# A 128 by 128 transpose moved from TensorE to VectorE in a fused conditioning and LoRA kernel

**Profiler page.** How to read it: one execution, slowest core, us unless ns; L and a number is a source line. 1 busy time by engine, 2 the same in 40 slices (tenths; PEclk the granted TensorE clock), 3 DMA queues, 4 the chain that set the end, 5 groups by cost and what they waited for, 6 DMA issues and landing times.

```text
span 497.6 us, 8605 instructions
## 1 busy us (share of the span) xinstructions
PE 490.4 (99%) x2792; PEld 481.7 (97%) x2792; DVE 362.7 (73%) x771; ACT 380.6 (76%) x740; POOL 123.5 (25%) x111
## 2 busy tenths in 40 slices
PE   7999999999999999999999999999999999999997
PEld 6989999999999999999999999999999999999997
DVE  4978777778787777777787777787877777777653
ACT  4888878887778787788787788877787877887620
POOL 2033213333113332023331133331133320233120
PEclk9999999999999999999999999999999999999999
DMA  8912121121121221221221211211212212211112
GB/s 308 369 43 77 54 84 68 59 87 61 67 84 42 84 84 42 84 84 42 84 82 44 84 73 54 84 52 74 84 44 82 84 42 84 84 42 43 45 42 84
DMA packets 11249, 40.07 MB, mean 81 GB/s; under 512 B 1250, under 2 KB 1634, under 8 KB 11234
## 3 DMA queue, kind: packets, MB, share of 16 engines
q1 hardware_dynamic: 11090, 39.36, 20.9%
q10 hardware_dynamic: 144, 0.52, 0.3%
HBM read 23.10 MB, written 16.78 MB: 80 GB/s over the span
## 4 chain that ended last, share of the span: by engine, by line
PE 92%; DMA 3%; SPq 1%; DVE 1%; ACT 1%; issue 0%
PE acc L593 77%; PE acc L625 9%; PE mixed L613 5%; DMA x_sb<-in_x 3%; SPq L209 1%; PE acc L619 1%; DVE w_raw L434 0%; ACT w_raw L331 0%; ACT x_parts L326 0%; DVE x_parts L426 0%; ACT y_moved L339 0%; DVE lb_lo L554 0%; SPq L203 0%; DVE w_raw L513 0%; SPq L213 0%
## 5 line engine op out<-in xcount | busy, mean ns | idle before, releaser
L339 ACT COPY y_moved<-w_raw 32x256 f32<-32x256 f32 x480 | 194.0, 404 | 39.3 <-DVE w_raw L434 33.3
L593 PE MATMUL acc<-w_hi,y_hi 128*128 128x384 f32 (+1 forms) x768 | 182.1, 342 | 1.6 <-ACT w_hi L312 1.6
L593 PE MATMUL acc<-w_hi,y_lo 128*128 128x384 f32 (+1 forms) x768 | 179.1, 338 | 0.0
L593 PE MATMUL acc<-w_lo,y_hi 128*128 128x384 f32 (+1 forms) x768 | 179.0, 338 | 0.0
L271 POOL TENSOR_TENSOR w_raw<-x_sb,bias 128x1024 f32<-128x1024 f32 x32 | 77.2, 2413 | 356.0 <-DVE low L490 287.6
L593 PEld LDWEIGHTS acc<-w_hi,y_hi 128*128 128x128 f32 x768 | 135.3, 188 | 9.1 <-issue 2.1
L593 PEld LDWEIGHTS acc<-w_hi,y_lo 128*128 128x128 f32 x768 | 138.6, 188 | 0.0
L593 PEld LDWEIGHTS acc<-w_lo,y_hi 128*128 128x128 f32 x768 | 138.5, 188 | 0.0
L434 DVE TENSOR_TENSOR w_raw<-mixed,w_raw 64x1024 f32<-64x1024 f32 x60 | 73.0, 1217 | 41.6 <-ACT w_raw L331 41.2
L442 DVE STREAM_TRANSPOSE y_turned<-y_moved 128x512 f32<-128x512 f32 x60 | 39.2, 691 | 53.7 <-ACT y_moved L339 53.7
L426 DVE TENSOR_TENSOR x_parts<-x_sb,x_parts 64x1024 fp32r<-64x1024 f32 x60 | 74.0, 1233 | 1.8
(11 more groups left out here) (49 smaller groups left out, 239.6 us busy)
## 6 DMA issues: line engine op xcount, KB each, us to landing
x_sb<-in_x SPq DMA_DIRECT2D x31, 512.0 KB, 3.3
out<-w_raw SPq DMA_DIRECT2D x31, 512.0 KB, 2.6
w_raw<-in_proj_w SPq DMA_DIRECT2D x8, 580.0 KB, 10.2
cw<-in_cond_w ACTq DMA_DIRECT2D x1, 512.0 KB, 3.7
x_sb<-in_x SPq DMA_DIRECT2D x2, 256.0 KB, 4.3
lb_raw<-in_lora_b SPq DMA_DIRECT2D x1, 512.0 KB, 15.9
bias<-in_base_b SPq DMA_DIRECT2D x1, 512.0 KB, 17.4
out<-w_raw SPq DMA_DIRECT2D x2, 192.0 KB, 1.9
```

Of the source, the lines that this page charges most:

```text
L339: done = nc.scalar.copy(y_moved[q * SQ:(q + 1) * SQ, g, :, :], piece.rearrange("m (k q a) -> m q k a", q=QUARTERS, a=SQ)[:, q, :, :])
L593: return nc.tensor.matmul(acc[:, c % 2, b, 0:hi - lo], y_part[:, c % 2, k, :], w_part[:, k, lo:hi], start=(k == 0 and product == 0), stop= ...
```

**Old kernel.**

| | before |
|---|---|
| time, median of 3 runs | 499.49 us (499.01 to 500.28) |
| the profiled execution, its own time | 499.68 us |
| its span in the profile | 497.6 us |
| PE busy | 490.4 us (99%) |
| ACT busy | 380.6 us (76%) |
| DVE busy | 362.7 us (73%) |
| POOL busy | 123.5 us (25%) |
| granted TensorE clock, as a share of full speed | 1.0 |

**Reference program.**

```python
W = weights[condition]
y = jnp.einsum('bct,bcd->bdt', x, W)                  # the conditioned mix

gate_logits = jnp.einsum('bsd,ed->bse', y, gate_w)
weights, selected = jax.lax.top_k(gate_logits, 2)
weights = jax.nn.softmax(weights, axis=2)
result = jnp.einsum('bsd,od->bso', y, base_w) + base_b
w_full = jnp.sum(jax.nn.one_hot(selected, 8) * weights[..., None], axis=2)
low = jnp.einsum('bsd,erd->ebsr', y, lora_A)
lora_out = jnp.einsum('ebsr,eor,bse->bso', low, lora_B, w_full)
out = x + result + 2.0 * lora_out
```

**Change tried.** The identity matrix and `transpose_low` on TensorE go. After VectorE has written `low`, it issues sixteen transposes of 32 by 32, each from its square of `low` (in SBUF) to the mirrored square in PSUM; the sixteen are independent of one another, and the last one signals `low_turned`. ScalarE waits on that for the high part, and GpSimd's addition of the bias, which waited on `low_ready`, waits on it too. In VectorE's order the low part of the transposed factors (`lowT_low`) comes ahead of both `x_low` instead of between them. For the last pair the transposed block lies in the other PSUM tensor, `mixed`. `SQ` is 32 and `QUARTERS` is 4.

```diff
         def lowT_block(c):
+            if c == LAST:
+                return mixed[:, 0, 0:P]
             return acc[:, c % 2, 0, BW:BW + P]
 
+        def square(q):
+            return slice(q * SQ, (q + 1) * SQ)
...
             def step(j, c, ahead=True):
-                pool.wait_ge(low_ready, 4 * j + c)
+                pool.wait_ge(low_turned, 4 * j + c)
                 add_bias(j, c - 1)
...
             def lowT_high(j, c):
-                act.wait_ge(lowT_done, 4 * j + c + 1)
+                act.wait_ge(low_turned, 4 * j + c + 1)
                 if c >= 1:
                     act.wait_ge(lora_done, 4 * j + c)
                 nc.scalar.copy(lowT_hi[:, :], lowT_block(c)).then_inc(lowT_hi_ready, 1)
...
                 dve.wait_ge(gate_ready, n)
-                if c >= 1:
-                    dve.wait_ge(lowT_done, n - 1)
                 nc.vector.tensor_tensor(low[:, :].rearrange("p (e r) -> p e r", r=RANK),
                                         acc[:, c % 2, 2, RANKS[0]:RANKS[1]].rearrange("p (e r) -> p e r", r=RANK),
                                         gate[:, :].unsqueeze(2).broadcast_to([P, NE, RANK]), ALU.mult) \
                     .then_inc(low_ready, 1)
+                dve.wait_ge(low_ready, n)
+                for q in range(QUARTERS):
+                    for e in range(QUARTERS):
+                        last = nc.vector.transpose(lowT_block(c)[square(e), square(q)], low[square(q), square(e)])
+                last.then_inc(low_turned, 1)
...
+                lowT_low(j, c - 1)
                 if split:
                     x_low(j, c + 2, 0)
-                lowT_low(j, c - 1)
-                if split:
                     x_low(j, c + 2, 1)
...
-            def transpose_low(j, c):
-                pe.wait_ge(low_ready, 4 * j + c + 1)
-                nc.tensor.matmul(lowT_block(c), low[:, :], ident[:, :], start=False, stop=True, is_transpose=True,
-                                 skip_group_check=True).then_inc(lowT_done, 1)
...
-                    if k == 3:
-                        transpose_low(j, c - 1)
...
-                        if b == 2 and k == 5:
-                            transpose_low(0, c - 1)
-                        if b == 1 and k == 0:
-                            transpose_low(0, c)
```

More of the change, by code:

```diff
@@ L84, in adaln_ffn_kernel @@
         cond_sb = sb("cond_sb", [1, B], I32)
-        ident = sb("ident", [P, P], F32)
         zeros = sb("zeros", [P, P], F32)
@@ L143, in adaln_ffn_kernel @@
         cw_ready = sem("cw_ready")
-        ident_zero = sem("ident_zero")
+        earlier_zero = sem("earlier_zero")
         consts_ready = sem("consts_ready")
@@ L174, in adaln_ffn_kernel @@
         low_ready = sem("low_ready")
-        lowT_done = sem("lowT_done")
+        low_turned = sem("low_turned")
         lowT_hi_ready = sem("lowT_hi_ready")
@@ L180, in adaln_ffn_kernel @@
         res_ready = sem("res_ready")
+        LAST = PAIRS - 1
         def turned_half(h):
@@ L185, in lowT_block @@
         def lowT_block(c):
+            if c == LAST:
+                return mixed[:, 0, 0:P]
             return acc[:, c % 2, 0, BW:BW + P]
+        def square(q):
+            return slice(q * SQ, (q + 1) * SQ)
         block = ctx.enter_context(nc.Block())
         LOOPS = (PAIRS - 8) // 4
-        LAST = PAIRS - 1
         WARM = 8
@@ L247, in _ @@
             nc.gpsimd.memset(w_pair[:, :, :], 0.0).then_inc(w_zero, 1)
-            nc.gpsimd.memset(ident[:, :], 0.0).then_inc(ident_zero, 1)
-            nc.gpsimd.memset(earlier[:, :, :], 0.0).then_inc(ident_zero, 1)
-            pool.wait_ge(ident_zero, 2)
+            nc.gpsimd.memset(earlier[:, :, :], 0.0).then_inc(earlier_zero, 1)
+            pool.wait_ge(earlier_zero, 1)
             for e in range(1, NE):
                 nc.gpsimd.memset(earlier[:, e, 0:e], 1.0).then_inc(consts_ready, 1)
-            nc.gpsimd.affine_select(out=ident[:, :], in_=ident[:, :], compare_op=ALU.not_equal, fill=1.0, base=0,
-                                    pattern=[[-1, P]], channel_multiplier=1).then_inc(consts_ready, 1)
             def select(j, c):
@@ L542, in _ @@
             x_low(0, 2, 1)
-            dve.wait_ge(consts_ready, NE)
+            dve.wait_ge(consts_ready, NE - 1)
             def step(j, c, ahead=True, split=True):
@@ L724, in _ @@
             mix_first(0, 1)
-            pe.wait_ge(consts_ready, NE)
             first_step()
```

**Outcome.** Change in run time: +9.0%.

The changed kernel takes 545.19 us in the median (544.75 to 546.09), the kernel before 499.85 us beside it: a ratio of 1.0904, with a 95% interval from 1.0875 to 1.0932. The prediction was 497.1 us, faster.

A forecast was written before the change was run, and what follows sets the result against it. The prediction took TensorE, busy for 99% of the span, as the bound. Removing 32 transposing matmuls saves 3.5 us, the last step loses 1.0, so 2.4 off 499.49 gives 497.1 us, range 495.5 to 500.5.

The forecast's parts named there:

- its transpose stands on its path with 0.11 us a step: TensorE, between two projection matmuls: the removed transposing matmul takes 0.11 us of its own; 32 of them are 3.5 us.
- sixteen squares cost about 2.0 us: VectorE, each step: sixteen 32 by 32 transposes estimated at about 2.0 us, from two small independent instructions starting 0.13 us apart.
- the chain by which VectorE and ScalarE prepare the next pair is not delayed: Each step: 1.35 us of the burst fall into VectorE idle time; ScalarE is not free before 214.0, so no delay.
- its gain of 2.4 us: Whole kernel: 3.5 us saved on TensorE less 1.0 us lost in the last step, so 2.4 us off 499.49.
- the last step loses about 1.0 us: Last step, without slack: after transposes and two copies the parts come near 484.1, where TensorE wants them at 483.12.
- The strongest way to the other side: At 0.19 us a square, sixteen take 3.0 us; 30 steps lose about 0.3 us each: 508 us; slower had 0.17.

**Why the prediction was wrong.**

The main cause of the loss is the time of the sixteen transposes on VectorE: 3.77 us in each step, against a forecast of 2.0. Each starts only when the one in front of it has ended, 0.235 us apart, because each writes another group of 32 partitions than its predecessor. With the squares of 32 by 32 written to other places, so that four in a row read one group and write one group (the result is then not the transpose), the burst took 2.06 us and the kernel 500.2 us instead of 545.2. That held whether the squares stayed in their group or crossed to another, and all wrote PSUM, so neither the crossing nor PSUM is the reason. In those two runs the first square of each further four started 0.014 us after the one in front of it had ended, the other three some 0.08 us before.

Point by point:

- **That TensorE bounds the kernel, and that its transpose stands on its path with 0.11 us a step: right for the kernel before.** With the burst at 2.06 us and GpSimd's bias addition released by `low` itself, as before the change, TensorE was the bound again (94% of the chain of waits), the step was 0.09 us shorter in the mean, and the kernel took 0.9971 of the time before (0.9951 to 0.9991).
- **That sixteen squares cost about 2.0 us: this step failed.** It was taken from two small neighbours 0.13 us apart, though each lasts 0.22. Those two work on all 128 partitions and start at the same one. The squares do not: in the loop over `e` inside `q` the output group changes with every square. In the runs they are 0.235 us apart where the group changes every time, and sixteen take 2.06 us where it changes only every fourth time. The Trainium skill, page VectorE: DVE Perf Modes, section Two Vector instructions with no wait between them, states that an instruction whose input or output starts in another group of 32 partitions than the last input or output in the same memory waits for all earlier ones to finish. The runs agree with that rule.

The timeline of the kernel before already had such cases:

```profile
204.79 0.95 DVE L510 TENSOR_TENSOR w_raw<-acc,w_raw 128x768 f32<-128x768 f32 x1
205.66 0.41 DVE L513 TENSOR_TENSOR w_raw<-acc,w_raw 128x256 f32<-128x256 f32 x1
...
213.13 1.24 DVE L426 TENSOR_TENSOR x_parts<-x_sb,x_parts 64x1024 fp32r<-64x1024 f32 x1
214.42 0.29 DVE L497 TENSOR_TENSOR lowT_lo<-acc,lowT_hi 128x128 fp32r<-128x128 f32 x1
214.74 1.22 DVE L426 TENSOR_TENSOR x_parts<-x_sb,x_parts 64x1024 fp32r<-64x1024 f32 x1
217.75 1.31 DVE L442 STREAM_TRANSPOSE y_turned<-y_moved 128x512 f32<-128x512 f32 x2 [1.79 <-ACT y_moved L339]
```

The two parts of `finish` (L510 and L513, which add the result up), both over all partitions, overlap by 0.08 us. `add_rest` (L434, which adds the two parts of the mix) started at 211.88 and took 1.22 us, and the first `x_low` (L426), which writes from another partition on, began at 213.13, after its end. The second `x_low` writes from the same partition on as `lowT_low` in front of it and reads from another; it began at 214.74, after that one's end at 214.71. So a change of the group that is read seems to hold as well, though no run shows it for squares. If it does, no order of the sixteen would help: each has its own pair of groups, so from one to the next the group read or the group written must change.

- **That the chain by which VectorE and ScalarE prepare the next pair is not delayed: wrong, as a consequence.** VectorE was busy for 11.26 us of a 15.05 us step before and for 15.71 of 16.49 after. The burst ate the 1.35 us of idle time ahead of the second `add_rest` and put that 2.5 us late, and ScalarE's eight moves then waited 0.98 us for it. With GpSimd's bias addition released by `low` itself and the squares at 3.77 us, the turn waited for these moves, and most steps took 16.0 us instead of some 15.1. In the changed kernel the two `x_low`, slowed as the next point tells, end later still (at 238.92 us, the moves at 238.44), and the turn follows them: most steps took 16.2 to 16.5 us.
- **A term that the prediction put at nothing: what else waits for the last square.** The bias addition on GpSimd does, and so it runs beside `x_low`, with which it collides: 1.66 us in the mean, where it was 1.23, and up to 2.36. With the bias addition released by `low` itself the kernel took 533.05 us, 12 us less. The collision alone is no cause of such a loss: moved onto `x_low` in the kernel before, it cost 3.0 us (502.16 us), because VectorE had idle time to give (1.79 us ahead of its turn in the step above). With the burst at 2.06 us and the collision left in, the kernel took 500.2 us, so the forecast's cost of the squares would not have been enough for its gain of 2.4 us. The Trainium skill, page SBUF — State Buffer, section Who interferes with whom, says that a VectorE instruction with two inputs in SBUF contends with a GpSimd instruction that reads SBUF, and that one with at most one such input, outside the two-port performance modes, does not. The traces agree: beside the bias addition `x_low`, with two inputs from SBUF, slows down, while the squares (3.77 us) and `add_rest` (1.22 us), with one, do not.
- **That the last step loses about 1.0 us: right in kind, mis-sized by the same estimate.** With a burst of 2.06 us and no collision TensorE waited 1.06 us there. With 3.77 us it waited 2.44 us for the first of the last two pairs and 1.43 us for the second, and after the first wait it had a granted clock of 0.5 (1.2 GHz) for a stretch in which the nine matmuls of `experts` took 2.7 us instead of 1.4. For the first step the prediction had no term: there TensorE waited 4.11 us, where it had waited 0.65, ran at a granted clock of 0.5 from 38.5 to 45.3 us, and the step took 20.0 us instead of 14.55. As written, the prediction's sums are also a little off (481.34 plus 2.0 plus 0.6 is 483.9 and not 484.1, and 3.5 less 1.0 is 2.5 and not 2.4), which matters little here.
- **The strongest way to the other side was named and priced too low.** Its mechanism was a burst so long that ScalarE's moves start late, at 0.19 us a square, 0.3 us lost in a step and 508 us. At 0.235 us a square and without the collision, most steps lost some 0.9 us and the kernel took 533 us.

The other part of the change, the low part of the turned factors ahead of `x_low`, is no part of the loss. With that order put back the kernel took 555.9 us, 11 us more.

**What to carry to other kernels.**

Before a burst of small VectorE instructions is put at the spacing of other small instructions, look whether those change the partitions they start at; if the burst changes its group of 32 with every instruction, as sixteen squares that make up a 128 by 128 transpose did here, count full durations one after another. When a semaphore is replaced by a later one, list everything that waits on it: an engine off the path that starts later may land on work that it collides with. Idle time on an engine can be spent once: the same collision cost 3 us where VectorE still had it, and 12 us where the squares had taken it.

**What was not expected of the hardware.**

- A transpose of 32 by 32 into PSUM lasts 0.22 us and is 0.235 us from the next when the output group changes; where the groups change only every fourth time the sixteen took 2.06 us, a mean of 0.13 us each.
- The bias addition beside `x_low` lengthened one `x_low` from 1.22 to 2.36 us in the changed kernel and to 3.34 us in the kernel before with that addition delayed.
- After 2.44 us without work TensorE ran at half its clock for a stretch, and so it did after the 4.11 us of the first step; around the 1.43 us wait near the end the granted clock stayed full (1.00 from 533 to 543.6 us).
